# Memory products in two halves of 64 rows, and sums turned by transpositions that accumulate

### What is the reference?

```python
sigma_q = elu(q) + 1                                        # b, 16 heads, s, 16
a_unnorm = einsum('bhsd,nhde->nbhse', sigma_q, memories)     # 4 banks n
norm = einsum('bhsd,nhd->nbhs', sigma_q, memory_norms)
a = a_unnorm / clip(norm, EPS)[..., None] * active
weights = softmax(bank_weights, axis=-1)
combined = einsum('nbhse,hn->bhse', a, weights)
out = combined.transpose(0, 2, 1, 3).reshape(b, s, HID) @ Wo.T
```

### Which lines change?

The product of a tile with its memories is split by rows of the contraction into two halves r of 64 rows (4 heads each). A half r takes rows 64r to 64r+63 of `sig` and of `mem`, and of `mem` only the 256 columns that are not zero for these rows. The results of half r, for both kc, fill one PSUM bank; the step r = 0 only takes its bank, and the step r = 1 issues the four products of the tile into both banks. VectorE and GpSimd work on the halves by r instead of kc, over the same number of elements. The four products of combT with the identity become transpositions (`is_transpose=True`) that accumulate in pairs. The assumed time of main goes from 0.86 for each of two steps to 0.0 and 1.1; NUDGE has other numbers throughout (cut here), so the order of steps changes in all stages.

```diff
--- before.py
+++ after.py
@@ -36,6 +36,7 @@
 MH, NB = 16, 4
 MD = D // MH
 HP = P // MD
+HALF = P // 2
 LN_EPS, RMS_EPS, MEM_EPS = 1e-5, 1e-6, 1e-6
 MASKED = -1e30
 ATT_SCALE = HD ** -0.5
@@ -91,43 +92,43 @@
 
 
 
-NUDGE = {("add", 0): 79.9, ("apply", 0): 24.9, ("apply", 1): -16.5, ("apply", 2): -4.9, ("bank_shift",): 86.3,
...
+NUDGE = {("add", 0): 84.9, ("apply", 0): 170.1, ("apply", 1): -5.8, ("bank_shift",): 127.1, ("bias",): -22.7,
...
 
 
 class Work:
@@ -522,9 +523,9 @@
             u = KC * (NT * b + i) + kc
             free = [(PE, "combT", *divmod(u // KC - 2, NT))] if u >= 4 else []
             prior = lambda e: [(e, "main", (u - 1) // (KC * NT), (u - 1) // KC % NT, (u - 1) % KC)] if u else []
-            w.add(PE, times[i], 0.86, "main", b, i, kc, after=[(DVE, "sq", b, kc)], behind=prior(PE), banks=(0, 1, 2),
-                  emptied=(DVE, "main", b, i, kc))
-            w.add(DVE, times[i], 0.61, "main", b, i, kc, after=[(PE, "main", b, i, kc), (DVE, "wgt", b)] + free,
+            w.add(PE, times[i], (0.0, 1.1)[kc], "main", b, i, kc, after=[(DVE, "sq", b, c) for c in range(KC)], behind=prior(PE),
+                  banks=(0, 1, 2), emptied=(DVE, "main", b, i, kc))
+            w.add(DVE, times[i], 0.61, "main", b, i, kc, after=[(PE, "main", b, i, 1), (DVE, "wgt", b)] + free,
                   behind=prior(DVE))
             w.add(POOL, times[i], 0.7, "main", b, i, kc, after=[(DVE, "main", b, i, kc)], behind=prior(POOL))
         t = NT * b + i - 2
@@ -749,7 +750,7 @@
         den = sb("den", [P, NT, KC, NB * HP])
         wgt = sb("wgt", [P, 2, NT, KC, NB * HP])
         scl = qa[:].rearrange("p b i h d -> p (b i h d)").bitcast(F32)\
-            .rearrange("p (u n c) -> p u n c", u=4, n=NB)
+            .rearrange("p (u k n c) -> p u k n c", u=2, k=KC, n=NB)
         cT = sb("cT", [P, 2, D])
         PS = ctx.enter_context(nc.psum_tensor("PS", [P, 8, 512], F32))
 
@@ -1220,21 +1221,31 @@
                                                late["mnorm"][:, kc], start=True, stop=True)
                         mm.then_inc(filled[bank], 1)
                     elif kind == "main":
-                        b, i, kc = a
+                        b, i, r = a
+                        bank = room(pe, kind, b, i, r)
+                        if r == 0:
+                            continue
                         if i == 0:
-                            out_of(pe, "mq", b, kc)
-                        bank = room(pe, kind, b, i, kc)
-                        pe.matmul(PS[:, bank], sig[:, b % 2, kc, i * P:(i + 1) * P], late["mem"][:, kc],
-                                  start=True, stop=True).then_inc(filled[bank], 1)
+                            for kc in range(KC):
+                                out_of(pe, "mq", b, kc)
+                        both = (PLACE[kind, b, i, 0][0], bank)
+                        for kc in range(KC):
+                            for r in range(2):
+                                rows = slice(r * HALF, (r + 1) * HALF)
+                                mm = pe.matmul(PS[:, both[r], kc * NB * HALF:(kc + 1) * NB * HALF],
+                                               sig[rows, b % 2, kc, i * P:(i + 1) * P],
+                                               late["mem"][rows, kc].rearrange("p (n c) -> p n c", n=NB)[:, :, rows],
+                                               start=(kc == 0), stop=(kc == KC - 1))
+                                if kc == KC - 1:
+                                    mm.then_inc(filled[both[r]], 1)
                     elif kind == "combT":
                         b, i = a
                         pe.wait_ge(summed, KC * (NT * b + i + 1))
                         bank = room(pe, kind, b, i)
                         for kc in range(KC):
-                            u = KC * (NT * b + i) + kc
                             for n in range(2):
-                                mm = pe.matmul(PS[:, bank, kc * P:(kc + 1) * P], scl[:, u % 4, n], ident_f,
-                                               start=(n == 0), stop=(n == 1))
+                                mm = pe.matmul(PS[:, bank, kc * P:(kc + 1) * P], scl[:, i % 2, kc, n], ident_f,
+                                               start=(n == 0), stop=(n == 1), is_transpose=True)
                         mm.then_inc(filled[bank], 1)
                     elif kind == "mem_out":
                         b, i = a
@@ -1753,16 +1764,17 @@
                         link(dve.tensor_tensor(wgt[:, b % 2], den[:], bankw[:].rearrange("p k n h -> p k (n h)")
                                                .unsqueeze(1).to_broadcast([P, NT, KC, NB * HP]), ALU.mult))
                     elif kind == "main":
-                        b, i, kc = a
-                        u = KC * (NT * b + i) + kc
-                        bank = made(dve, kind, b, i, kc)
-                        if u >= 4:
-                            made(dve, "combT", *divmod(u // KC - 2, NT))
+                        b, i, r = a
+                        t = NT * b + i
+                        bank = made(dve, kind, b, i, r)
+                        if t >= 2:
+                            made(dve, "combT", *divmod(t - 2, NT))
+                        heads = slice(r * HP // 2, (r + 1) * HP // 2)
                         dve.tensor_tensor(
-                            scl[:, u % 4].rearrange("p n (h d) -> p (n h) d", h=HP),
-                            PS[:, bank].rearrange("p (n d) -> p n d", d=MD),
-                            wgt[:, b % 2, i, kc].unsqueeze(2).to_broadcast([P, NB * HP, MD]), ALU.mult)\
-                           .then_inc(taken[bank], 1)
+                            scl[:, i % 2, :, :, r * HALF:(r + 1) * HALF].rearrange("p k n (h d) -> p (k n) h d", d=MD),
+                            PS[:, bank].rearrange("p (m h d) -> p m h d", m=KC * NB, d=MD),
+                            wgt[:, b % 2, i].rearrange("p k (n h) -> p (k n) h", n=NB)[:, :, heads].unsqueeze(3)
+                            .to_broadcast([P, KC * NB, HP // 2, MD]), ALU.mult).then_inc(taken[bank], 1)
                     elif kind == "join":
                         f, b, n = a
                         m = JOINED.index((f, b))
@@ -1915,11 +1927,10 @@
                             ys[f], bass.IndirectOffsetOnAxis(xin[:, j % NXIN, D + 1:D + 2].bitcast(I32), axis=0),
                             yo[:, j % NYO], None).then_inc(y_stored[j % NYO], 16)
                     elif kind == "main":
-                        b, i, kc = a
-                        u = KC * (NT * b + i) + kc
-                        out_of(pool, kind, b, i, kc)
-                        pool.tensor_tensor(scl[:, u % 4, 0:2], scl[:, u % 4, 0:2], scl[:, u % 4, 2:4], ALU.add)\
-                            .then_inc(summed, 1)
+                        b, i, r = a
+                        out_of(pool, kind, b, i, r)
+                        half = scl[:, i % 2, :, :, r * HALF:(r + 1) * HALF]
+                        pool.tensor_tensor(half[:, :, 0:2], half[:, :, 0:2], half[:, :, 2:4], ALU.add).then_inc(summed, 1)
 
         nums = [s.num for s in sems]
         assert max(nums) - min(nums) == len(nums) - 1
```

More of the change, by code:

```diff
@@ new lines @@
+NUDGE = {("add", 0): 84.9, ("apply", 0): 170.1, ("apply", 1): -5.8, ("bank_shift",): 127.1, ("bias",): -22.7,
+         ("clear", 1): -3.2, ("clear", 2): -1.6, ("clear", 3): 30.6, ("combT", 0): -21.1, ("combT", 2): 2.2,
+         ("combT", 3): 1.3, ("constants",): -8.4, ("copy", 0): -2.8, ("copy", 2): -11, ("cosines", 0): -3.9,
+         ("cosines", 1): -0.3, ("cosines", 2): -44.6, ("cosines", 3): -0.3, ("count", 0): 5.4, ("den", 0): -76.8,
+         ("den", 1): -60, ("den", 3): -6.6, ("down", 0): 53, ("down", 1): -3.3, ("f_apply", 0): 16.3,
+         ("f_apply", 1): 29.4, ("f_apply", 2): 4, ("f_apply", 3): 32.1, ("f_pow", 0): -16.4, ("f_pow", 1): 14.6,
+         ("f_pow", 2): 105.5, ("f_pow", 3): -3, ("f_scale", 1): -56.8, ("f_scale", 2): -50.7, ("f_scale", 3): 7.8,
+         ("f_stats", 1): -21.8, ("f_stats", 2): 9.1, ("f_stats", 3): 44.8, ("f_turn", 0): -70.7, ("f_turn", 1): -46.1,
+         ("f_turn", 2): 124.8, ("f_turn", 3): -18.7, ("fetch", 0): -21.9, ("fetch", 1): -102.6, ("first", 0): 26.5,
+         ("first", 1): -1.4, ("first", 2): 1.8, ("first", 3): 0.7, ("first_keysT",): 11, ("gate_up", 0): 247.6,
+         ("gate_up", 1): 1.4, ("hidden", 0): 9.7, ("hidden", 1): -0.3, ("inv_rms", 0): -0.7, ("inv_rms", 1): 9.2,
+         ("inv_rms", 2): 63.8, ("inv_rms", 3): -209.4, ("join", 0): 5.2, ("join", 1): 54.5, ("keys", 0): -30,
+         ("keys", 2): -2.4, ("keys", 3): -63.1, ("keysT", 0): -41, ("keysT", 1): 18.1, ("keysT", 2): 17.3,
+         ("late",): 39.2, ("load_experts",): -1.7, ("load_late",): -0.1, ("load_x", 0): 16.5, ("load_x", 1): 12.9,
+         ("main", 0): 33.1, ("main", 1): -57.3, ("main", 2): 113, ("main", 3): 27.1, ("masks",): -9.6,
+         ("mean_square", 0): 2.5, ("mean_square", 1): 10.6, ("mean_square", 2): -16.3, ("mean_square", 3): -12.2,
```

(21 more changed lines are left out.)

### What does the profiler show before the change?

How to read it: one execution, slowest core, us unless ns; L and a number is a source line. 1 busy time by engine, 2 the same in 40 slices (tenths; PEclk the granted TensorE clock), 3 DMA queues, 4 the chain that set the end, 5 groups by cost and what they waited for, 6 DMA issues and landing times.

```text
span 513.0 us, 11026 instructions
## 1 busy us (share of the span) xinstructions
PE 474.1 (92%) x3385; PEld 332.9 (65%) x3385; DVE 366.4 (71%) x1066; ACT 266.9 (52%) x642; POOL 249.5 (49%) x309
## 2 busy tenths in 40 slices
PE   6999999999999999999999879999999999999960
PEld 3546676767766777667777637576658777677740
DVE  5999999799899586753445647856996785444473
ACT  4579899898888855233333415535114533333320
POOL 6409468089260065564324655327772767343350
PEclk9999999999999899799999999999999999999995
DMA  5663710120120425363335492013122456433496
GB/s 186 235 267 145 181 28 13 63 85 24 61 95 2 125 78 160 95 199 118 113 99 174 75 194 41 1 42 114 55 85 90 145 161 202 123 107 110 156 296 196
DMA packets 43736, 60.78 MB, mean 118 GB/s; under 512 B 5856, under 2 KB 38240, under 8 KB 43040
## 3 DMA queue, kind: packets, MB, share of 16 engines
q1 hardware_dynamic: 33152, 37.72, 24.1%
q0 software_dynamic: 9984, 21.83, 14.1%
q10 hardware_dynamic: 544, 0.52, 0.3%
HBM read 28.89 MB, written 25.00 MB: 105 GB/s over the span
## 4 chain that ended last, share of the span: by engine, by line
PE 68%; DVE 21%; ACT 4%; issue 3%; DMA 2%; SPq 0%; DVEq 0%; ACTq 0%
PE PS L1178 18%; PE PS L1198 13%; DVE qa L1524 9%; PE PS L1072 4%; PE PS L1048 3%; PE PS L1190 3%; PE PS L1227 3%; PE PS L1168 3%; PE PS L1134 2%; PE PS L1123 2%; PE PS L1208 2%; PE PS L1236 2%; PE PS L1244 2%; DMA kbd<-ys 2%; PE PS L1074 2%
## 5 line engine op out<-in xcount | busy, mean ns | idle before, releaser
L1914 POOL DMA_INDIRECT ys<-yo,xin x78 | 76.6, 983 | 90.2 <-DVE yo L1735 80.8
L1178 PE MATMUL PS<-wexp,xTt 128*128 x312 | 107.5, 471 | 0.9 <-ACT xTt L1388 0.7
L1524 DVE TENSOR_REDUCE qa<-PS 128x1 f16<-128x512 f32 (+3 forms) x176 | 101.6, 636 | 4.6 <-PE PS L1050 4.0
L1350 ACT ACTIVATE prob<-PS 128x512 f16<-128x512 f32 (+1 forms) x176 | 92.2, 564 | 14.1 <-PE PS L1074 12.5
L1899 POOL DMA_INDIRECT xs<-xn,pos x64 | 62.6, 978 | 66.9 <-DVE pos L1609 50.4
L1198 PE MATMUL PS<-wexp,hT 88*128 x312 | 80.5, 387 | 2.4 <-ACT hT L1400 2.2
L1394 ACT ACTIVATE th<-PS 128x176 f32<-128x176 f32 x78 | 24.7, 317 | 89.8 <-PE PS L1178 89.8
L1178 PEld LDWEIGHTS PS<-wexp,xTt 128*128 128x128 f32 x312 | 55.4, 193 | 24.3 <-issue 3.3
L1722 DVE SCALAR_TENSOR_TENSOR sg<-th,PS 128x176 f32<-128x176 f32 x78 | 26.2, 336 | 58.3 <-ACT th L1394 58.0
L1072 PE MATMUL PS<-qT,kbd 128*128 128x512 f16 (+3 forms) x256 | 62.4, 302 | 1.2 <-ACT prob L1350 1.0
L1198 PEld LDWEIGHTS PS<-wexp,hT 88*128 88x128 f32 x312 | 55.1, 191 | 12.5 <-issue 4.4
(11 more groups left out here) (209 smaller groups left out, 834.8 us busy)
## 6 DMA issues: line engine op xcount, KB each, us to landing
xin<-xs SPq DMA_DIRECT2D x78, 129.0 KB, 2.2
wexp<-in_experts SPq DMA_DIRECT2D x4, 1216.0 KB, 9.6
kbd<-ys SPq DMA_DIRECT2D x18, 256.0 KB, 4.0
xs<-zeros SPq DMA_DIRECT2D x32, 129.0 KB
xn<-xn SPq DMA_DIRECT2D x8, 512.0 KB, 3.3
xall<-ys POOLq DMA_DIRECT2D x6, 512.0 KB, 6.3
out<-xall SPq DMA_DIRECT2D x8, 256.0 KB, 3.4
kbd<-kT SPq DMA_DIRECT2D x60, 32.0 KB, 1.9
```

The source lines that it names most:

```text
L1178: mm = pe.matmul(PS[:, bank, 0:2 * FI], xTt[:, j % NXT, kc * P:(kc + 1) * P], wexp[:, bass.ds(expert[f, j], 1), kc * 2 * FI:(kc + 1) * 2 * FI]
L1350: act.activation(prob[:, u % NPR, 0:nr * w], PS[:, bank, 0:nr * w], ACT.Exp, scale=ATT_SCALE)\
L1524: dve.tensor_reduce(qa[:, b % 2, i, REP * g + r0:REP * g + r0 + nr, HD], PS[:, bank, 0:nr * w].rearrange("p (r w) -> p r w", r=nr), AX.X, ...
L1914: pool.indirect_dma_start(ys[f], bass.IndirectOffsetOnAxis(xin[:, j % NXIN, D + 1:D + 2].bitcast(I32), axis=0), yo[:, j % NYO], None).then ...
```

### How fast was the old version?

| | us |
|---|---|
| median of 3 runs (513.87 to 517.14) | 514.54 |
| the profiled execution's own time | 514.8 |
| its span in the trace | 513.0 |
| PE busy | 474.1 |
| DVE busy | 366.4 |
| ACT busy | 266.9 |
| POOL busy | 249.5 |

### Faster or slower?

Change in run time: -1.7%.

The changed kernel takes 506.23 us (median of 10 runs, 501.43 to 509.26), against 514.25 us before (10 runs beside it). The ratio is 0.983 with a 95% interval of 0.979 to 0.987: 8.0 us less. The ratios here leave disturbed runs out, the medians do not. The profiled execution of the changed kernel took 509.15 us, one of its longest, so what single times of its trace show is on the slow side.

A forecast was written before the change was run, and what follows sets the result against it. TensorE was taken to bound the memory stretch until about 355 us, then mostly VectorE. Savings of 10.4 and 7.2 us, less 2 us for row changes, left 15.6 us, 10 us counted: 504.5 us, range 497.5 to 512 us.

The forecast's parts named there:

- five slots: Products of a memory tile: eight half-row instructions pair only across halves, 1.07 us instead of 1.72, 10.4 us over 16 tiles.
- The change between full and half rows: TensorE in the memory stretch: changing between full and half rows takes 2 us off the 17.6 us saved.
- The transpositions halve the sums: combT's four identity products per tile: 0.44 us as transpositions instead of 0.89 us, 7.2 us over 16 tiles.
- How much shows: Memory stretch, 299 to 385 us: 10 us of the 15.6 us saved on TensorE counts for the kernel's time.
- the last third of the stretch: Memory stretch after about 355 us: waits run mostly on VectorE, so perhaps a third of the saving is kept there.
- banks have to be waited for: Memory stretch: a tile takes two of three banks at once, which adds waits; no separate size given.
- The order of steps: All other steps: their new order is worth a few us either way, inside the range.
- The slower side that was named: Memory tiles: halves do not overlap, bank waits cost 11 us against 7.2 us saved, 518.5 us; slower by over 1%: 0.05.

### Why the prediction came out right

**The outcome.** The kernel became 8.0 us faster, 506.23 us, mainly because TensorE has less to do in the memory layer, in an order of steps fitted to it: with products over all 128 rows put back it took 509.5 us, with the plain sums put back as well 512.7 us. The two savings are thus worth 6.4 us together (3.3 and 3.1 us, a split that is not clear of noise), and the new order and layout without them 2.1 us (beside a kernel before at 514.8 us). Forecast were 504.5 us and a range of 497.5 to 512 us. The number is nearer than its parts: the halves work in another way than was assumed, too much of the saving was kept, and the order of steps made up for some of that. That they nearly cancel is luck.

**The halves overlap, in four pairs and not in five slots.** The forecast took the two 64-row halves of the array to work at once while instructions start in order, so that only neighbours of different halves pair up: five slots of 0.215 us, 1.07 us. Measured were 1.06 us, and 1.73 us for the same eight over all rows, but not in five slots. The eight start in four full pairs, 6 or 7 ns apart within a pair, which would be 0.86 us; 0.2 us are the price of going from full to half rows. Nor do they start in order: over all rows the instruction that completes the first half's result is the sixth to start, by halves it is the seventh, beside the last of the other half. The size of this term was right by luck. The Trainium skill, "TensorE: Matmul & The Clock Gate", Part 3 on packing small matmuls, says that products on different row groups run at the same time; this case's trace agrees, with 1.06 against 1.73 us. The same section of the Trainium skill says that MATMULs start and end in strict program order; the starts in this case's trace do not agree.

**The change between full and half rows.** The forecast took 2 us off for it. Measured are 0.35 to 0.40 us a tile, some 6 us over 16 tiles: the pairs start later by 93 and 104 ns, what follows them by 97 ns, and its second instruction by another 56 to 104 ns, each against the same place with full rows. The Trainium skill, "TensorEngine Tiling (Array Packing)", Key Properties, says that a change of the tiling mode drains the engine; the later starts at each change agree with it. The forecast's 10.4 us for the halves less 2 us for the change are 8.4 us, and the trace gives some 8 us: two errors of the forecast that cancel.

**The transpositions halve the sums.** Forecast 0.44 for 0.89 us a tile, measured 0.44 us. Alone, in the old order, they brought 512.4 us, 2.4 us less, of 7.2 us on TensorE.

**How much shows.** The forecast kept 10 of 15.6 us, on the ground that the last third of the stretch runs on VectorE, which plans routes while it weighs, and that banks have to be waited for. The size was too high: 6.4 us with the order held. Three things can take the other 9 us or so; how they divide stays open.

- VectorE. Its share of the chain of waits is larger where TensorE has less to do: 24.4 of the 72 us from 313.2 to 385 us in the changed kernel, 10.1 us with both savings undone. So the forecast's reason has something for it. With half of the weighing left out, 8.5 us of VectorE's work, the kernel took 504.3 us, only 1.9 us less and within noise; but the weighing is only 3.2 of the 24.4 us, and the norms, weights and routes, which are most of the rest, were not tried.
- The clock. The forecast did not name it. The mean granted clock over the span was 0.977 before, 0.975 with both savings undone, 0.971 with the plain sums gone and 0.963 with the halves too (means of 10 to 25 executions). Less work alone does not do it: with the transpositions alone, in the old order, it was 0.976. In the profiled executions the stretch from 295 to 385 us had 1.00, 0.98, 0.92 and 0.87, but these are single ones: that with both savings undone was the fastest of its kernel, that of the changed kernel one of its slowest. A clock of 0.87 over 90 us, at levels of 1.0 and 0.5, is 23 us at the lower level, 1.2 GHz; by this estimate it takes away up to 12 us of TensorE's work. What brings a fall is not shown: from 290 to 295 us, in front of the first, TensorE was busy for 3.05 of 5 us, where it had been busy for 3.94 us before, but with both savings undone it was 2.88 us and no fall followed until 319 us. Within one kernel the executions with the lower mean clock are the longer ones: the changed kernel took 501.43 us at 0.977 and 508.73 us at 0.957. Straight lines through the runs fall by 3.5 us for 0.01 of clock there and by 3.1 us before. Read at 0.970 they would make the two savings worth 9.4 us instead of 6.4 us. But that is a relation between runs and not shown as a cause, and what filling the gaps did (next point) speaks against it.
- The next wait. With 59 additional products in TensorE's gaps the mean clock rose to 0.972 and the stretch ended 6.4 us earlier, at 378.0 us, but the kernel took 506.9 us. In the profiled executions 4 us of it are lost behind the stretch: TensorE waited for loads of expert rows, for 0.60 us at 426 us and for 1.86 us at 478 us, and near the end the clock fell.

**The order of steps.** The forecast called the new order worth a few microseconds either way. Alone it is, with 2.1 us. But together with the two savings it is worth about 16 us (ratios of 1.015 and 0.983), and this term the forecast had far too small. With all else of the change and the old table of rank shifts, from which the fixed order is made, the kernel took 525.4 us, 9.9 us more than the median of the one before it, in an order in which 88% of TensorE's steps (973 of 1107) stand where they stood. TensorE had gaps there (busy for 5.69 of 10 us at 390 us) and the mean clock was 0.941 to 0.958. The likely reason, which no run isolates, is that the shifts were fitted to the lengths and conditions of the old steps, and a tile now takes two banks at once. The slower side that was named, halves that don't overlap, did not occur; the real danger was the order.

### What carries over to other kernels?

Block-diagonal products in float32 gain from being split by rows into parallel halves (1.73 to 1.06 us a tile), and sums that are turned anyway gain from transpositions that accumulate (0.89 to 0.44 us). Group the products by halves where you can, since each change between full and half rows and back cost 0.35 to 0.40 us here. And count only a third to two fifths of such a saving for the end when the engine that gets faster has neighbours close behind it (2.4 of 7.2 us and 6.4 of some 15 us here): look at what the chain of waits runs through next, and at the clock. When a static order was fitted to the old lengths, fit it again before judging the edit: here the same edit was 1.7% faster with a fitted order and 1.5% slower without.

### What did the hardware show that was not expected?

- The granted clock of TensorE depends on how its work lies: its mean over the span was 0.969 to 0.987 before, 0.957 to 0.977 with the change, and 0.941 to 0.958 with the same work in the badly fitted order.
- Filling its gaps with 59 products of ones, with the order of all other steps as it was, raised the mean from 0.963 to 0.972 and brought the end of the stretch forward by 6.4 us in the profiled executions, and gained nothing overall.
- Float32 products on different halves of the rows pair fully, although each stands in the trace as two MATMUL instructions behind each other: four pairs of 216 ns, 6 or 7 ns apart within a pair. Entering and leaving this mode cost 0.35 to 0.40 us.
- Float32 transpositions can accumulate in PSUM, and four of 128 x 128 add 0.44 us where four products with the identity add 0.89 us.
